# Inverting the delta rule's triangular blocks as two 16x16 halves with matmuls between them

## The chip, the cores and the metric

The kernel runs on one core of one Trainium2 chip. The metric is the device time of one execution in microseconds (us), as the median of several runs. One further execution is taken with the hardware profiler, and all rows below come from it.

## The reference, cut to what matters

A small vision tower runs over 32 images of 36 patches each (1,152 tokens of width 128, in nine tiles of 128 tokens). It has a patch embedding, an attention layer, a routed layer with 64 experts, then the delta-rule attention that the change touches, and a routed layer with 8 experts. The delta rule is a recurrence over the 32 images (`slen` is 32 here), for each patch position and each of 8 heads:

```python
def step(W, inp):
    qt, kt, vt, bt = inp
    v_old = jnp.einsum('bhd,bhde->bhe', kt, W)
    delta = bt * (vt - v_old)
    W = W + jnp.einsum('bhd,bhe->bhde', kt, delta)
    out = jnp.einsum('bhd,bhde->bhe', qt, W)
    return (W, out)
_, out = jax.lax.scan(step, W0, (q, k, v, beta))
```

The kernel does not run the recurrence. For one patch position and head the 32 deltas obey a linear system with a unit lower triangular 32x32 matrix, made of the keys' products k_i.k_j. So it inverts that matrix and multiplies the scaled values by the inverse. A tile holds four patch positions of 32 images, which gives 4 x 8 such matrices in a tile.

## The kernel before, in words

No scheduler is involved. Each engine has a function of its own (`@block.tensor`, `@block.scalar`, `@block.gpsimd`, `@block.vector`), written in the order in which that engine runs, and semaphores (`wait_ge`, `then_inc`) tie the engines together. TensorE, VectorE and ScalarE are called PE, DVE and ACT.

The nine tiles go through the delta rule in three groups (`GROUPS`): tiles 0 to 2, 3 to 5 and 6 to 8. A group has 16 slots, i = 0 to 15, two for each of the 8 heads (queries, keys). In a slot PE makes the features (`project_features`, L743 and L744), ACT takes both relu parts (L1186, L1187), and DVE multiplies them (`product`, L1801). After each head PE makes the products of the keys (`gram`, L760), and ACT copies them (`copy_gram`). Two buffers of PSUM alternate, so PE can start the features of slot i only when DVE is done with slot i-2.

After its 16 slots a group's matrices are solved, spread over the slots of the next group:

- `group_scales`, `decayed_gram` (L1855, L1857): DVE scales the products and masks them to strictly lower triangular.
- `to_lanes` (L1868): DVE transposes, so that each of 128 x 8 matrices lies in a lane.
- `solve_rows` (L1876, L1878): steps j = 1 to 30 of an elimination in the lanes, each of one multiplication and one addition over j x (31-j) elements a lane. The table `STEPS` says which slot runs which steps.
- `from_lanes` (L1885): DVE transposes the inverses back; the semaphore `solved` tells PE.

Then each tile goes through `solve_all` (PE, L803: 32 matmuls of 32x32 by 32x64, the inverse times the scaled values), `delta_of` (ACT copy, L1207, L1208), `outputs` (PE, L823; then DVE, and ACT for `ACT_HALVES`, divide by the denominator), `outputs_T` (PE, L833; ACT copy), `project` (PE, L839 and L841), and a layer norm (`add_projected`, `norm_affine`, `last_norm` on DVE, with the root on GpSimd). For tiles 0 to 2 these are put in the slots of the third group by `output_step`. For tiles 3 to 8 they stand written out after the slots; this is called the tail below. The tail ends where PE starts `shared_up` (L877), the first matmuls of the last layer.

In the tail before, DVE mixes the steps of the last group (tiles 6 to 8) with the outputs of tiles 3, 4 and 5.

SP loads the last layer's three weight blocks of 2 MB: w1 after `unsort_ps`, w3 when all nine tiles are solved (`e_ps`), w2 when all are projected (`y_ps`).

Of the kernel before, what the change touches and what calls it, by code (L numbers as in the profile page):

```python
# [48 lines left out]
CONST = [("ident", 128), ("maskimg", PI), ("maskU", 32), ("maskT", 32), ("triS", 128), ("triI", 128),  # L49
# [17 lines left out]
def vit_kernel(nc, A, out, stop=99, dbg=None):  # L67
    with ExitStack() as ctx:
# [77 lines left out]
        inverse_T = solved.rearrange("p (q t) -> p q t", t=32)  # L146
# [5 lines left out]
        gk4, lower = sb("gk4", [128, NH * 128]), sb("lower", [128, NH * 128])  # L152
        ov_wd, ov_wu = gk4, lower
        lower3 = lower.rearrange("p (s t) -> p s t", t=32)
        term = k64.rearrange("p a b -> p (a b)")
        PLACE = [0, 0, 0, 0, 1, 2, 0, 1, 2]
        delta = [by_head(t) for t in (rk.rearrange("p a b -> p (a b)")[:, 0:NH * 65], regW[:, 12440:12960], regW[:, 12960:13480])]
        outs = [regW[:, 15024:15536], regW[:, 9344:9856], regW[:, 9856:10368]]
        outT = [key.rearrange("p a b -> p (a b)")[:, 0:512], regW[:, 10368:10880], regW[:, 13480:13992]]
# [24 lines left out]
        def sems(*names):  # L184
            for n in names:
# [11 lines left out]
             "xT_ps", "xT_done", "scores_ready", "solved", "e_ps", "delta_done",  # L197
# [58 lines left out]
        E_BANK = [7, 7, 7, 7, 0, 7, 3, 1, 0]  # L256
        O_BANK = [(3, 4), (3, 4), (3, 4), (3, 4), (1, 2), (0, 7), (4, 3), (2, 1), (7, 0)]
# [4 lines left out]
        for g in range(3):  # L262
            if g:
                UNITS += [("sum", g - 1, 1)]
            for h in range(NH):
# [3 lines left out]
                if h == 4:  # L269
# [4 lines left out]
        STEPS = [{3: (1, 3), 4: (3, 6), 5: (6, 9), 6: (9, 11), 7: (11, 13), 8: (13, 15), 9: (15, 17), 10: (17, 19), 11: (19, 21),  # L274
# [7 lines left out]
        ACT_HALVES = {3: (0, 1), 4: (0, 1), 5: (0, 1), 6: (1,), 7: (1,), 8: (1,)}  # L282
# [24 lines left out]
        def _(sp):  # L307
# [25 lines left out]
            if stop > 3:  # L333
# [34 lines left out]
        def _(pe):  # L368
# [419 lines left out]
            def solve_all(b):  # L788
                g = GROUP[b]
                pe.wait_ge(S["solved"], g + 1)  # L790
# [3 lines left out]
                if b == 4:  # L794
                    pe.wait_ge(S["unit_used"], len(UNITS))
                elif b >= 6:
                    pe.wait_ge(S["ot_done"], b - 2)
                else:
                    upto(pe, "delta_done", min(b, 4))
                for h in range(NH):  # L800
                    o = E_BANK[b] * 512 + h * 64
                    for p in BLOCKS:
                        last = nc.tensor.matmul(ps[p, o:o + 64], inverse_T[p, (b - GROUPS[g][0]) * NH + h, :], rhs_v[b % 6][p, h, :],  # L803
                                                start=True, stop=True)
                last.then_inc(S["e_ps"], 1)

            def outputs(b):
# [8 lines left out]
                elif b == 4:  # L816
                    pe.wait_ge(S["gram_used"], 3 * NH)
                elif b >= 6:
                    pe.wait_ge(S["y_done"], b - 2)
                for h in range(NH):  # L820
# [60 lines left out]
            def output_step(g, i):  # L881
                c, k = divmod(i - 3, 5)
                if g == 2 and c >= 0:
                    if k == 0 and c:
                        project(c - 1)
                    if k == 0:
                        solve_all(c)
                    elif k == 2:
                        outputs(c)
                    elif k == 4:  # L890
                        outputs_T(c)
# [43 lines left out]
            solve_all(3)  # L935
            solve_all(4)
            outputs(3)
            solve_all(5)
            outputs(4)
            outputs_T(3)  # L940
            outputs(5)
            project(3)
            outputs_T(4)
            project(4)
            outputs_T(5)
            project(5)
            solve_all(6)
            solve_all(7)
            outputs(6)
            solve_all(8)  # L950
# [81 lines left out]
        def _(act):  # L1032
# [163 lines left out]

            def copy_sums(g, half):
# [3 lines left out]
                nc.scalar.activation(sumsT[:], unit_at(n, 0, 384), ACT.Copy).then_inc(S["sums_copied"], 1)  # L1201

# [37 lines left out]

            tokens_T(0)
            for g in range(3):
                for h in range(NH):
                    if g and h == 0:
                        copy_sums(g - 1, 1)
                    relu_parts(g, h, 0)
                    if g and h == 0:
                        copy_gram(g - 1, NH - 1)
                    if g == 0 and h == 1:
                        tokens_T(1)  # L1250
                    if g == 0 and h == 2:
                        act.wait_ge(S["beta_ps"], 1)
                        nc.scalar.activation(beta[:], bank(XT_BANK[1], NT * NH).rearrange("p (t h) -> p t h", h=NH),
                                             ACT.Sigmoid).then_inc(S["beta_done"], 1)
                    relu_parts(g, h, 1)
# [6 lines left out]
                    if g == 2:  # L1262
                        for i in (2 * h, 2 * h + 1):
                            c, k = divmod(i - 3, 5)
                            if c >= 0 and k == 0:
                                delta_of(c)
                            elif c >= 0 and k == 4:
                                outputs_T(c)
            copy_sums(2, 1)
            copy_gram(2, NH - 1)  # L1270
            outputs_T(2)
            delta_of(3)
            delta_of(4)
            delta_of(5)
            scale_outputs(3)
            outputs_T(3)
            scale_outputs(4)
            outputs_T(4)
            scale_outputs(5)
            outputs_T(5)  # L1280
            delta_of(6)
# [65 lines left out]
        def _(pool):  # L1347
# [44 lines left out]
            unsort(0)  # L1392
            for b, k in NORMS:
# [745 lines left out]
```

## Time and profile before

| | |
|---|---|
| median of 3 runs | 571.24 us (569.32 to 574.08) |
| the profiled execution's own time | 572.11 us |
| its span, first to last instruction | 570.2 us |
| mean granted TensorE clock | 0.94 of full |
| slots of group two (tiles 3 to 5) | 299 to 348 us |
| slots of group three (tiles 6 to 8), with tiles 0 to 2 solved and put out | 348 to 410 us |
| tail: tiles 3 to 8 | 410 to 463.5 us |
| last layer | from 463.5 us |

Busy times are shares of these stretches. An engine that is busy for nearly the whole of a stretch bounds it; where none is, waits between engines do. A PE record's end is modelled, so the distance from one start to the next says more about a PE pass than its length.

### The profile page before, as it was taken

To read this page: it belongs to the slowest core of one execution; us is meant where nothing else is said; L and a number is where in the kernel's file an instruction comes from. 1 tells how busy PE (TensorE), PEld (TensorE's weight loads), DVE (VectorE), ACT (ScalarE), POOL (GpSimd) and SP (SyncE) were. 2 spreads that over 40 slices of the span, in tenths; PEclk is the share of its full clock that TensorE was granted. 3 is DMA by queue.
4 is the path that set the end of the run, shared out by engine and by line. 5 is a ranking of instruction groups with operands and counts; after the bars stand their busy time and mean duration, and the time that the engine had idled before them with its cause. 6 is when DMAs were issued, how large, how long until landed. Compare 5 with 4: busy or idle time off the path is not lost.

```text
span 570.2 us, 12072 instructions
## 1 busy us (share of the span) xinstructions
PE 469.9 (82%) x4809; PEld 322.5 (57%) x4809; DVE 401.4 (70%) x1020; ACT 209.2 (37%) x435; POOL 45.8 (8%) x85
## 2 busy tenths in 40 slices
PE   7989778698658859599998787799654799999996
PEld 3555444357612229597654343456444667699996
DVE  0469997696759983736546998899999856324474
ACT  1136612255374414412543242334113453234520
POOL 0020021003000000012000000000010230100012
PEclk9999989999969978879999899989787799999999
DMA  8997000000030000000300000000000160000001
GB/s 261 433 393 166 1 1 2 0 1 2 2 111 0 1 1 2 1 2 18 132 2 1 1 2 1 2 3 2 1 4 1 39 260 1 1 1 1 2 1 43
DMA packets 5784, 27.07 MB, mean 47 GB/s; under 512 B 865, under 2 KB 3553, under 8 KB 4833
## 3 DMA queue, kind: packets, MB, share of 16 engines
q1 hardware_dynamic: 5728, 26.30, 13.1%
q8 instruction: 39, 0.64, 0.5%
q14 instruction: 17, 0.13, 0.1%
HBM read 25.70 MB, written 0.59 MB: 46 GB/s over the span
## 4 chain that ended last, share of the span: by engine, by line
DVE 40%; PE 40%; issue 10%; ACT 4%; DMA 2%; POOL 1%; SPq 1%; DVEq 1%; ACTq 0%; POOLq 0%
PE ps L636 6%; PE ps L1000 5%; DVE regA L1801 5%; DVE lower L1878 4%; DVE k L1876 4%; PE ps L743 4%; PE ps L621 3%; PE ps L744 3%; DVE regA L1749 3%; PE ps L1012 2%; PE ps L659 2%; DVE regA L1783 2%; DMA regA<-in_patches 2%; DVE HA L1425 2%; PE ps L965 1%
## 5 line engine op out<-in xcount | busy, mean ns | idle before, releaser
L1801 DVE SCALAR_TENSOR_TENSOR regA<-ps,regW 128x384 f32<-128x384 f32 x96 | 49.1, 553 | 15.8 <-ACT regW L1186 14.8
L743 PE MATMUL ps<-regW 128*128 128x384 f32 x96 | 43.1, 531 | 15.3 <-DVE regA L1801 13.0
L1186 ACT ACTIVATE regW<-ps 128x384 f32<-128x384 f32 x48 | 23.6, 492 | 73.3 <-PE ps L744 73.3
L1783 DVE COPY_PREDICATED regA<-masks,ps 128x768 f32<-128x768 uint8 x45 | 40.5, 1020 | 0.2 <-DVE ball L1770 0.2
L659 PE MATMUL ps<-ball,regW 128*128 x256 | 33.3, 294 | 8.8 <-DVE ball L1787 6.1
L744 PE MATMUL ps<-regW 128*128 128x384 f32 x96 | 40.0, 499 | 0.0
L659 PEld LDWEIGHTS ps<-ball,regW 128*128 128x128 f32 x256 | 32.2, 206 | 10.1 <-issue 10.0
L690 PE MATMUL ps<-ohs,regA 128*128 128x384 bf16 x96 | 25.1, 345 | 15.2 <-ACT ball L1157 9.8
L1144 ACT ACTIVATE ball<-ps 128x128 f32 x80 | 22.2, 278 | 38.1 <-PE ps L659 20.4
L2023 DVE TENSOR_TENSOR regA<-ps,regA 128x512 f32<-128x512 f32 x16 | 11.1, 692 | 34.2 <-ACT regA L1316 34.2
L1749 DVE COPY regA<-ps 128x128 f32 x64 | 18.7, 291 | 20.3 <-PE ps L659 11.9
L1878 DVE TENSOR_TENSOR lower<-lower,k 128x30 f32<-128x30 f32 (+14 forms) x90 | 30.0, 333 | 3.1
L743 PEld LDWEIGHTS ps<-regW 128*128 128x128 f32 x96 | 15.1, 193 | 29.0 <-DVE regA L1801 21.3
L1000 PE MATMUL ps<-ball,regW 128*128 x256 | 31.1, 275 | 0.5 <-issue 0.5
L1876 DVE TENSOR_TENSOR k<-lower 128x30 f32<-128x30 f32 (+14 forms) x90 | 29.8, 331 | 2.0
L1000 PEld LDWEIGHTS ps<-ball,regW 128*128 128x128 f32 x256 | 29.8, 192 | 1.1 <-issue 1.1
L1383 POOL TENSOR_TENSOR rstd<-rstd,mhalf 128x1 f32<-128x1 f32 x36 | 20.6, 572 | 121.2 <-DVE rstd L1722 97.1
L396 PE MATMUL ps<-zb,oneb 128*128 128x512 bf16 x120 | 28.8, 386 | 0.0
L621 PE MATMUL ps<-ball 128*128 128x384 bf16 x162 | 27.7, 326 | 0.1
L760 PEld LDWEIGHTS ps<-regA 128*32 128x32 f32 x1152 | 18.2, 113 | 15.9 <-issue 12.5
L744 PEld LDWEIGHTS ps<-regW 128*128 128x128 f32 x96 | 18.5, 193 | 13.1 <-issue 0.6
L1170 ACT ACTIVATE masks<-ball,cst 128x1152 uint8<-128x1152 f32 x15 | 18.7, 1254 | 19.2 <-DVE regA L1783 19.2
(305 smaller groups left out, 925.9 us busy)
## 6 DMA issues: line engine op xcount, KB each, us to landing
regW<-in_w SPq DMA_DIRECT2D x3, 2048.0 KB, 7.9
regW<-in_wd SPq DMA_DIRECT2D x1, 4096.0 KB, 18.9
regW<-in_wu SPq DMA_DIRECT2D x1, 4096.0 KB, 29.1
regA<-in_tab SPq DMA_DIRECT2D x2, 1024.0 KB, 18.8
regW<-in_qkw SPq DMA_DIRECT2D x1, 1544.0 KB, 6.2
regA<-in_patches SPq DMA_DIRECT2D x1, 1296.0 KB, 10.5
regA<-in_patches SPq DMA_DIRECT2D x1, 972.0 KB, 12.3
cst<-in_consts SPq DMA_DIRECT2D x1, 877.5 KB, 9.4
```

The lines of the kernel that those rows point to most:

```text
L396: nc.tensor.matmul(ps[:, o:o + 512], oneb[:], zb[:], start=True, stop=True)
L621: last = nc.tensor.matmul(ps[:, 1536 + g * 512:1536 + g * 512 + 384], parts[i][:, t * 128:(t + 1) * 128], perms[t % 4][:, g * 384:(g + 1) ...
L636: last = nc.tensor.matmul(ps[:, o:o + 128], unperm[s_][:, i * 128:(i + 1) * 128], yrows[:, s_, :], start=(s_ == 0), stop=(s_ == NT - 1))
L659: last = nc.tensor.matmul(ps[:, o:o + 128], wt, B[4][:, bass.ds(at[i], 128)], start=True, stop=True)
L743: nc.tensor.matmul(unit_at(n, 0, 384), w[:, HD + 1:TURNS], x, start=True, stop=True)
L744: post(nc.tensor.matmul(unit_at(n, 1, 384), w[:, 0:2 * HD], x, start=True, stop=True), "unit_ps")
L1000: last = nc.tensor.matmul(ps[:, o:o + 128], wt, B[4][:, bass.ds(starts[k % 4], 128)], start=True, stop=True)
L1749: done(dve, nc.vector.tensor_copy(B5u[:, bass.ds(at[i], 128)], ps[:, o:o + 128]), "upper_copied")
L1783: post(nc.vector.copy_predicated(dst, m[:, c * 384:(c + 1) * 384].unsqueeze(1).to_broadcast([128, 2, 384]), src), "tab_used")
L1801: ins = nc.vector.scalar_tensor_tensor(featT[:, r % 6, low, :, 0 if side else 33:32 if side else 65], unit_at(n, 1, 384).rearrange("p (c t ...
L1876: own(nc.vector.tensor_tensor(t, lower3[:, 0:j, j:j + 1].to_broadcast([128, j, n]), lower3[:, j:j + 1, j + 1:32].to_broadcast([128, j, n]) ...
L1878: own(nc.vector.tensor_tensor(rest_, rest_, t, ALU.add))
```

## The change

It does six things together.

1. The lanes invert only the two 16x16 diagonal halves of each matrix, both in one instruction (`pair16`; the second half lies 528 elements on). There are 14 steps in place of 30, each over 2 x j x (15-j) elements. The mask `maskU` drops the lower left 16x16 block.
2. PE couples the halves. `solve_all` becomes three passes of 32 matmuls each: `solve_firsts` (the inverses times the values), `cross` (the lower left block times minus the first half's result), and `solve_seconds` (the inverses times the values plus the cross term).
3. Between the passes stand copies: `copy_firsts` (ACT), and `add_crossed` (DVE, tiles 0 to 2 and 6 to 8), or, for tiles 3 to 5, a matmul by the identity that adds the values in PSUM, and `copy_crossed` (ACT).
4. The scale moves from the values to the inverses: `from_lanes` now waits for its own transpose and multiplies 768 elements a partition. `copy_lower_left` (ACT) keeps the right half of the block from `graw`, and its left half is zeroed once by GpSimd.
5. The steps of a tile stand in slots i = 5c+1 to 5c+4, and its transposition in slot 5c+6. In the tail `from_lanes(2)` comes ahead of the outputs of tiles 3 to 5 on DVE, and ACT scales only one half of those outputs.
6. Buffers move. The load of w1 now waits for `e_ps` too, like w3.

```diff
-        STEPS = [{3: (1, 3), 4: (3, 6), 5: (6, 9), 6: (9, 11), 7: (11, 13), 8: (13, 15), 9: (15, 17), 10: (17, 19), 11: (19, 21),
...
+        STEPS = {3: (1, 3)}
+        STEPS.update({i: (i - 1, i) for i in range(4, 16)})
...
-        ACT_HALVES = {3: (0, 1), 4: (0, 1), 5: (0, 1), 6: (1,), 7: (1,), 8: (1,)}
+        ACT_HALVES = {3: (1,), 4: (1,), 5: (1,), 6: (1,), 7: (1,), 8: (1,)}
...
-                sp.wait_ge(S["unsort_ps"], NT)
+                sp.wait_ge(S["e_ps"], NT)
                 load(w1, A["w1"], "in_ffn2")
-                sp.wait_ge(S["e_ps"], NT)
                 load(w3, A["w3"], "in_ffn2")
...
+            def cross(b):
+                g = GROUP[b]
+                pe.wait_ge(S["first_done"], b + 1)
+                pe.wait_ge(S["half_ready"], g + 1)
+                if b in ADDED_BY_PE:
+                    nc.tensor.matmul(bank(E_BANK[b]), I, homes[b % 6], start=True, stop=False)
+                for h in range(NH):
+                    o = E_BANK[b] * 512 + h * 64
+                    for p in BLOCKS:
+                        last = nc.tensor.matmul(ps[p, o:o + 64], lower_left[g % 2][p, b - GROUPS[g][0], h, :], firsts[b % 2][p, h, :],
+                                                start=b not in ADDED_BY_PE, stop=b not in ADDED_BY_PE or h == NH - 1)
+                last.then_inc(S["cross_ps"], 1)
+
+            def solve_seconds(b):
+                g = GROUP[b]
+                pe.wait_ge(S["cross_done"], b + 1)
...
             def output_step(g, i):
-                c, k = divmod(i - 3, 5)
+                c, k = divmod(i - 1, 5)
                 if g == 2 and c >= 0:
                     if k == 0 and c:
+                        outputs_T(c - 1)
+                    if k == 1 and c:
                         project(c - 1)
...
+                    if k < 4:
+                        (solve_firsts, cross, solve_seconds, outputs)[k](c)
...
+            def copy_firsts(b):
+                act.wait_ge(S["first_ps"], b + 1)
+                upto(act, "cross_ps", b - 1)
+                nc.scalar.activation(firsts[b % 2], by_head(bank(E_BANK[b])), ACT.Copy, scale=C["minus_first"]).then_inc(S["first_done"], 1)
...
                 for j in range(a, b):
-                    n, rest_ = 31 - j, lower3[:, 0:j, j + 1:32]
-                    t = term[:, 0:n * j].rearrange("p (s t) -> p s t", t=n)
+                    n, rest_ = 15 - j, pair16[:, :, 0:j, j + 1:16]
+                    t = term[:, 0:2 * n * j].rearrange("p (c s t) -> p c s t", c=2, t=n)
...
+                nc.vector.tensor_tensor(inverse_T[g % 2].rearrange("p (t h) x -> p t h x", h=NH),
+                                        solved[:, 0:768].rearrange("p (t h x) -> p t h x", h=NH, x=32),
+                                        hscs[:, a:b, 2, :].unsqueeze(3).to_broadcast([128, 3, NH, 32]),
+                                        ALU.mult).then_inc(S["inverse_ready"], 1)
+
+            def add_crossed(b):
+                dve.wait_ge(S["cross_ps"], b + 1)
+                upto(dve, "e_ps", b - 1)
+                nc.vector.tensor_tensor(crossed[b % 2], by_head(bank(E_BANK[b])), rhs_v[b % 6], ALU.add).then_inc(S["cross_done"], 1)
```

On PE, at the start of the tail, tiles 3 to 5 are solved before as follows (L803 is `solve_all`, L823 `outputs`, L785 the values, L833 `outputs_T`):

```order
L785 MATMUL ps<-vbw,regW 128x512
L803 MATMUL ps<-ohs,regW 32x64 x32
L803 MATMUL ps<-ball,regW 32x64 x32
L823 MATMUL ps<-rk,ball 32x65 x32
L803 MATMUL ps<-ball,regW 32x64 x32
L823 MATMUL ps<-regW,ball 32x65 x32
L833 MATMUL ps<-cst,regW 128x128 x4
L823 MATMUL ps<-regW,ball 32x65 x32
```

At the same place in the changed kernel (L807 is `solve_firsts`, L816 and L820 `cross`, L830 `solve_seconds`, L856 `outputs`):

```order
L807 MATMUL ps<-ohs,regW 32x64 x32
L807 MATMUL ps<-ball,regW 32x64 x32
L816 MATMUL ps<-ohs,cst 128x512
L820 MATMUL ps<-ball,regW 32x64 x32
L807 MATMUL ps<-ball,regW 32x64 x32
L816 MATMUL ps<-ball,cst 128x512
L820 MATMUL ps<-ball,regW 32x64 x32
L830 MATMUL ps<-ball,regW 32x64 x32
L816 MATMUL ps<-ball,cst 128x512
L820 MATMUL ps<-ball,regW 32x64 x32
L830 MATMUL ps<-ball,regW 32x64 x32
L856 MATMUL ps<-rk,ball 32x65 x32
```

Three passes of solving became nine and three additions, and the transpositions of tiles 3 to 5 no longer stand between the outputs.

On DVE the last group's inversion ends before like this (L1876 and L1878 are a step's multiplication and addition, L1895 and L1897 an output's denominator, L1885 the transposition back, L1906 the norm of tile 3):

```order
L1895 SCALAR_TENSOR_TENSOR hscs<-ps,hscs 128x4
L1897 RECIPROCAL hscs<-hscs 128x4
L1876 TENSOR_TENSOR k<-lower 128x108
L1878 TENSOR_TENSOR lower<-lower,k 128x27x4
L1876 TENSOR_TENSOR k<-lower 128x84
L1878 TENSOR_TENSOR lower<-lower,k 128x28x3
L1876 TENSOR_TENSOR k<-lower 128x58
L1878 TENSOR_TENSOR lower<-lower,k 128x29x2
L1876 TENSOR_TENSOR k<-lower 128x30
L1878 TENSOR_TENSOR lower<-lower,k 128x30
L1885 STREAM_TRANSPOSE regW<-lower 128x32x32
L1906 BN_STATS stats<-ps 128x6
```

In the changed kernel it ends like this (L1957 and L1959 are a step, L1964 the transposition, L1968 the scaling of the inverses, L1986 to L1991 the output of tile 3):

```order
L1957 TENSOR_TENSOR k<-lower 128x52
L1959 TENSOR_TENSOR lower<-lower,k 128x2x13x2
L1957 TENSOR_TENSOR k<-lower 128x28
L1959 TENSOR_TENSOR lower<-lower,k 128x2x14
L1963 MEMSET lower 128x32
L1964 STREAM_TRANSPOSE regW<-lower 128x32x32
L1968 TENSOR_TENSOR ball<-regW,hscs 128x768
L1986 SCALAR_TENSOR_TENSOR hscs<-ps,hscs 128x4
L1990 RECIPROCAL hscs<-hscs 128x4
L1991 TENSOR_TENSOR regW<-ps,hscs 128x256
```

The outputs of tiles 3 to 5 now stand behind the transposition and the scaling, where before they stood among the steps.

## Rows read from the trace of the kernel before

**Rows 1.** The page: busy us of each engine; the chain that ended last, by engine.

```profile
PE 469.9 (82%) x4809; PEld 322.5 (57%) x4809; DVE 401.4 (70%) x1020; ACT 209.2 (37%) x435; POOL 45.8 (8%) x85
DVE 40%; PE 40%; issue 10%; ACT 4%; DMA 2%; POOL 1%; SPq 1%; DVEq 1%; ACTq 0%; POOLq 0%
```

**Rows 2.** Windows by stage: length, busy us (count) by engine, granted clock, DMA, GB/s.

```profile
299.00:348.00 49.00, 39.29 (x496) 20.10 (x492) 41.17 (x99) 17.94 (x43) 0.00 (x0) 0.97 0.00 1
348.00:410.30 62.30, 51.12 (x960) 31.96 (x961) 56.33 (x151) 21.45 (x52) 3.11 (x6) 0.94 0.01 2
410.30:445.90 35.60, 19.98 (x435) 15.57 (x434) 32.82 (x96) 9.13 (x33) 2.10 (x4) 0.79 0.01 2
445.90:463.50 17.60, 15.26 (x441) 13.85 (x440) 11.81 (x55) 7.61 (x23) 6.30 (x13) 0.88 0.33 122
```

**Rows 3.** Timeline of PE: start us, length us; features; in brackets the wait ahead.

```profile
279.08 0.81 PE L743 MATMUL ps<-regW 128*128 128x384 f32 x2
...
299.20 0.91 PE L743 MATMUL ps<-regW 128*128 128x384 f32 x2
...
320.59 1.65 PE L743 MATMUL ps<-regW 128*128 128x384 f32 x2 [2.07 <-DVE regA L1801]
...
348.03 0.91 PE L743 MATMUL ps<-regW 128*128 128x384 f32 x2 [1.27 <-DVE regA L1801]
```

**Rows 4.** Timeline of DVE: steps of the elimination, 30 and 108 elements.

```profile
415.15 0.19 DVE L1876 TENSOR_TENSOR k<-lower 128x30 f32<-128x30 f32 x1
415.37 0.19 DVE L1878 TENSOR_TENSOR lower<-lower,k 128x30 f32<-128x30 f32 x1
...
416.66 0.27 DVE L1876 TENSOR_TENSOR k<-lower 128x108 f32<-128x108 f32 x1
```

**Rows 5.** Groups of instructions, 300 to 460 us: busy us, mean ns, idle before.

```profile
L1801 DVE SCALAR_TENSOR_TENSOR regA<-ps,regW 128x384 f32<-128x384 f32 x64 | 32.7, 553 | 5.3 <-ACT regW L1186 4.4
...
L785 PE MATMUL ps<-vbw,regW 128*128 128x512 f32 x18 | 10.4, 697 | 0.0
...
L1855 DVE TENSOR_TENSOR gk<-regW,hscs 128x768 f32<-128x768 f32 x3 | 2.9, 952 | 0.0
...
L1208 ACT ACTIVATE regW<-ps 128x512 f32<-128x512 f32 x4 | 2.4, 588 | 0.0
...
L1847 DVE TENSOR_TENSOR attw<-ps,hscs 128x512 f32<-128x512 f32 x2 | 1.4, 692 | 0.1
```

**Rows 6.** Timelines of DVE and PE in the tail, from its start to its end.

```profile
410.29 0.18 DVE L1828 TENSOR_SCALAR hscs<-ps 128x12 f32<-128x12 f32 x1
...
430.13 0.16 DVE L1895 SCALAR_TENSOR_TENSOR hscs<-ps,hscs 128x4 f32<-128x4 f32 x1
...
430.69 0.38 DVE L1876 TENSOR_TENSOR k<-lower 128x240 f32<-128x240 f32 x1
...
443.89 2.03 DVE L1885 STREAM_TRANSPOSE regW<-lower 128x1024 f32<-128x1024 f32 x1
...
447.58 1.93 PE L803 MATMUL ps<-attw,regW 32*32 32x64 f32 x64
...
459.81 0.49 PE L839 MATMUL ps<-HA,cst 128*128 128x128 f32 x2 [0.69 <-ACT regW L1223]
...
461.02 0.60 PE L833 MATMUL ps<-cst,regW 128*128 128x128 f32 x4
461.46 0.82 PE L851 MATMUL ps<-cst,HB 128*128 128x128 f32 x6
...
463.53 6.00 PE L877 MATMUL ps<-regA,tokw 128*128 128x384 f32 x16
```

**Rows 7.** Timeline of PE: one pass of 32 small matmuls (64 records), the next work.

```profile
360.06 1.09 PE L803 MATMUL ps<-attw,regW 32*32 32x64 f32 x64
361.09 0.91 PE L743 MATMUL ps<-regW 128*128 128x384 f32 x2
```

**Rows 8.** Timeline of PE: the last layer's first expert.

```profile
498.51 3.83 PE L1000 MATMUL ps<-ball,regW 128*128 x32 [0.47 <-issue]
```

**Rows 9.** The page's DMA issues: KB each, median us to landing.

```profile
regW<-in_w SPq DMA_DIRECT2D x3, 2048.0 KB, 7.9
```

More of the change, by code:

```diff
@@ L802, in solve_all @@
                     for p in BLOCKS:
-                        last = nc.tensor.matmul(ps[p, o:o + 64], inverse_T[p, (b - GROUPS[g][0]) * NH + h, :], rhs_v[b % 6][p, h, :],
+                        last = nc.tensor.matmul(ps[p, o:o + 64], inverse_T[g % 2][p, (b - GROUPS[g][0]) * NH + h, :], rhs_v[b % 6][p, h, :],
+                                                start=True, stop=True)
+                last.then_inc(S["first_ps"], 1)
+            def cross(b):
[13 more added lines that the diff above has]
+                pe.wait_ge(S["cross_done"], b + 1)
+                for h in range(NH):
+                    o = E_BANK[b] * 512 + h * 64
+                    for p in BLOCKS:
+                        last = nc.tensor.matmul(ps[p, o:o + 64], inverse_T[g % 2][p, (b - GROUPS[g][0]) * NH + h, :], crossed[b % 2][p, h, :],
                                                 start=True, stop=True)
@@ L934, in _ @@
             values(2, 1)
-            solve_all(3)
-            solve_all(4)
+            solve_firsts(3)
+            solve_firsts(4)
+            cross(3)
+            solve_firsts(5)
+            cross(4)
+            solve_seconds(3)
+            cross(5)
+            solve_seconds(4)
             outputs(3)
-            solve_all(5)
+            solve_seconds(5)
             outputs(4)
+            outputs(5)
+            solve_firsts(6)
+            solve_firsts(7)
             outputs_T(3)
-            outputs(5)
+            cross(6)
+            outputs_T(4)
+            cross(7)
             project(3)
-            outputs_T(4)
+            solve_firsts(8)
+            solve_seconds(6)
+            outputs_T(5)
             project(4)
-            outputs_T(5)
+            cross(8)
+            solve_seconds(7)
+            outputs(6)
             project(5)
[L947 to L950, printed above, removed]
+            solve_seconds(8)
             outputs(7)
@@ L1195, in copy_gram, with copy_lower_left @@
                                      ACT.Copy).then_inc(S["gram_used"], 1)
+            def copy_lower_left(g):
+                act.wait_ge(S["gram_used"], NH * (g + 1))
+                if g == 0:
+                    act.wait_ge(S["half_zero"], 1)
+                if g >= 2:
+                    act.wait_ge(S["cross_ps"], GROUPS[g - 2][1])
+                nc.scalar.activation(lower_left[g % 2][:, :, :, 16:32], graw[g % 2][:, :, :, 16:32], ACT.Copy).then_inc(S["half_ready"], 1)
             def copy_sums(g, half):
@@ L1248, in _ @@
                         copy_gram(g - 1, NH - 1)
+                    if g and h == 1:
+                        copy_lower_left(g - 1)
                     if g == 0 and h == 1:
@@ L1261, in _ @@
                         tokens_T(2)
[L1262 to L1268, printed above, removed]
             copy_sums(2, 1)
             copy_gram(2, NH - 1)
+            copy_lower_left(2)
             outputs_T(2)
+            copy_firsts(3)
+            copy_firsts(4)
+            copy_crossed(3)
+            copy_firsts(5)
+            copy_crossed(4)
             delta_of(3)
+            copy_crossed(5)
             delta_of(4)
@@ L1983, in _ @@
             last_norm(3)
+            outputs(6)
             norm_affine(5)
-            outputs(6)
             last_norm(4)
+            outputs(7)
             last_norm(5)
-            outputs(7)
             outputs(8)
```

120 lines of the change are left out of this document (75 added, 45 removed), and 3 rows, old and new, of the table STEPS.

## Prediction

> **What bounds the kernel now.** I read the page first. PE is busy for 82% of the span and DVE for 70%, and the chain that ended last lies on each of them for 40% [rows 1]. No single engine bounds the whole, so the question has to be asked by stage. The windows by stage answer it [rows 2]. In the slots of group two DVE is busy for 41.2 of 49.0 us and PE for 39.3. In the slots of group three DVE has 56.3 of 62.3 and PE 51.1. In the tail up to the last inverses DVE has 32.8 of 35.6, PE only 20.0. After them PE has 15.3 of 17.6. So DVE sets the pace in three of four stages, and the elimination steps are what it does beyond the slots' own work. The timeline shows how it reaches PE: PE waits up to 2.07 us for DVE's product before it may start the next features, and its clock suffers, since the pair of matmuls after that wait takes 1.65 us where 0.91 is usual [rows 3]. The tail's third stage has a granted clock of 0.79 [rows 2].
>
> **The steps on DVE.** A 30-element instruction takes 0.19 us and the next starts 0.22 after it; one of 108 elements takes 0.27, thus about 0.30 from start to start [rows 4]. That is 0.19 us plus 0.00105 us an element. Before, a group has 60 instructions over 9,920 elements a lane (twice the sum of j(31-j)): 11.4 + 10.4 = 21.8 us. After, it has 28 over 2,240 (twice the sum of 2j(15-j)): 5.3 + 2.4 = 7.7 us. **DVE loses 14.1 us a group.** No row has the new form with one more dimension; the bound is a price per inner row, but the trace's halves with 30 rows of one element and one row of 30 cost the same to 0.02 us, so I take none. What is added on DVE: the scaling of the inverses at 0.95 us (L1855 has the same 768 elements), with 0.1 for the wait on its own transposition, and `add_crossed` at 0.69 for six tiles (L1847) [rows 5].
>
> **Group two's slots.** From slot 3 on, nothing but a step (0.55 us) is left beside a product pair (2 x 0.553 us [rows 5]), so DVE needs some 1.6 us a slot. PE needs 1.8: in the first group, which has no steps, the features of slot 7 start at 279.08 and those of the next group at 299.20, 20.1 us later, and in the timeline PE's waits for DVE in between stay under 0.3 us [rows 3]. Up to slot 5 nothing changes except 1.3 us (slot 4's steps shrink from six instructions to two), since the scaling, masking and transposing that come first are the same. The features of slot 7, which waited for DVE's product of slot 5, started at 320.59 and now start at 319.3. Add 20.1: group three's first features start at 339.4 to 339.7, where they started at 348.03 [rows 3]. The transposition with the scaling (3.2 us) falls where the first group leaves DVE idle for 3.4 us. **Gain 8.3 us.** PE is the bound from then on.
>
> **Group three's slots.** The stretch from its first features to the first scaling of the tail took 410.29 - 348.03 = 62.3 us [rows 3, 6]. Group two's slots take 40.5 us by the above, of which 3.7 is waiting for DVE's scaling, masking and transposing. On top PE has the tiles 0 to 2. One pass of 32 small matmuls takes 1.03 us from its start to the next work's [rows 7]. There are now nine solving passes and three output passes (12 x 1.03 = 12.4), two transpositions at 0.44 and two projections at 1.21 (3.3) [rows 6]: 15.7 us. The last key products and two transpositions ahead of the scaling add 2, and about 2 of the 3.7 waited go, as the passes fill them. That gives 56.4. DVE has 56.3 - 14.1 + 1.0 + 2.1 = 45.3 us of work in it, so PE bounds. The copies of ACT and DVE between passes (0.59 and 0.69) [rows 5] stand a slot apart from the next pass, with 1.5 us of features between, except once: the first `add_crossed` stands behind the masking, and PE waits for it some 1 us, which is in the overlap above. **Gain 5.9 us**, and six more passes are paid in it.
>
> **The tail.** Let its start be the scaling at 410.29. Before, the last inverses are ready at 445.9, and `shared_up` starts at 463.53: 35.6 and 53.2 us after it [rows 2, 6].
> DVE now: 35.6 - 14.1 for the steps, - 1.7 for the denominators of three tiles (430.13 to 430.69, thus 0.56 each [rows 6]) that stand behind it now, + 1.05 for scaling: the inverses are ready at 20.9.
> PE meanwhile: it has room for tile 3's first pass at 4.7, and for the rest when the values of tiles 6 to 8 are scaled, at 6.7. Then come eleven passes (1.03 each) and three additions by the identity, each like a values matmul of 128x512 (1.0 for its two records at a full clock; 0.697 is the overlapping length of one) [rows 5]: 14.5, thus 21.2. Both ends meet.
> After that: what stood in the last 17.6 us, plus six passes (6.2), plus the transpositions and projections of tiles 3 to 5, which ran beside the elimination before (3 x 1.65 = 5.0) [rows 6]: 28.8. The tail is 21.2 + 28.8 = 50.0 us. **Gain 3.2 us.** Here is where most of the 14 us goes: PE's work, hidden under DVE before, is now exposed.
>
> **Smaller edits.** The load of w1 moves from the idle stretch near 268 us to a little before w2's. Now w1 and w3 go out when tile 8 is solved, and w2 when it is projected, which is about when `shared_up` starts (463.53 [rows 6]); the first expert is needed at 498.51 [rows 8], and both move together. A block takes 7.9 us [rows 9], so even if all three went out at `shared_up` they would take 24 of 35 us. Cover is 11 us; if it were gone PE would wait for the excess. GpSimd's zeroing and `copy_lower_left` (0.5 us of ACT, idle for over half of each stage [rows 2]) cost nothing. The half of the outputs that goes to DVE costs 3 x 0.45 us, inside the 28.8.
>
> **What I take off.** The sum is 8.3 + 5.9 + 3.2 = 17.4 us at an undisturbed clock. Two places keep waits of 1.5 to 2 us for PE: slots 5 to 7 of group two, and the outputs of tile 6 behind the norms of tiles 4 and 5 in the tail. After such a wait before, three items took 1.6 us too long, of which the row shows 0.74 [rows 3]. I take off 2 x 1.6, and forecast a gain of 14 us. The profiled execution took 572.11; 558.1 by it. The median stands 0.9 lower: **557 us**.
>
> **A rule against it.** In the second loop the next features start 1.03 us after a small pass, which is 64 records at 16 ns, with no gap to be seen [rows 7]. The Trainium skill (TensorEngine Tiling (Array Packing), Key Properties) says that a change of tiling mode drains TensorE. By that rule each added pass would cost more than its 1.03 us, and the gain would shrink to that of rival (c); the row has a change of shape on both sides inside its 1.03 us, so the trace does not bear a large price out.
>
> **The rivals.**
> (a) *The clock in the tail stays as before*, at 0.79. The pass at 447.58 took 1.93 us [rows 6] where 1.09 is usual [rows 7], a factor of 1.75. With some 38 us of PE passes in the tail, a fully low clock would add 27 less 6 of absorbed waits: 21 us. At 0.79 (four tenths of the time low) it is 8.5: 565.5 us. For it: waits of 1 to 2 us for ACT and DVE remain in the last part. Against it: the second loop ahead of the tail has no long wait left, and the passes of tiles 3 to 5 are dense.
> (b) *The low clock holds the whole tail*, and the three serial passes with their copies never fill PE enough: 557 + 21 = 578 us, slower than before. It decides from the point at which two thirds of the tail run low (14 of 21 us). Only the low rows at 0.79 in a stage where PE was busy for 56% speak for it.
> (c) *PE empties between large and small matmuls.* One price for that is the length of a short matmul, half of the 0.49 us of L839's two records [rows 6]: 0.2 us; the change adds 18 passes, each with a change of shape ahead and behind, so 36 x 0.2 = 7 us: 564 us. The 1.03 us of [rows 7] speaks against it.
> (d) *The handoffs in group three bind*: each of the three tiles waits some 2 us in the ring PE, ACT, PE, DVE, PE, and the second loop gains nothing: 563 to 565. DVE's 45.3 of 56.4 us speak against it, its uneven slots 2 to 4 for it.
> (e) *More is gained*: the tail needs only its own passes, 6.7 + 14.5 + 24, with no waits, and no clock loss appears: 8 us more, 549.
>
> **How the numbers follow.** Forecast (552 to 562): 0.56; (a) 0.15; (b) 0.04; (c) 0.04; (d) 0.09; (e) 0.12. About 1% (5.7 us) is what a measurement can tell from no change. Range 549 to 566: it takes in (e), (c), (d) and most of (a). Faster by over 1% (below 565.5): forecast, (c), (d), (e) and a third of (a), 0.87; within 1%: 0.09; slower: 0.04.
>
> **What would show it.** Right: about 40 us from the second group's first features to the third's, and 56 to the tail's scaling; 28 instructions of steps a group at 7.7 us; the inverses at 21 us into the tail and `shared_up` at 50; a granted clock over 0.9 in the tail; no wait at the last layer's first expert. Wrong: a step instruction well over 0.27 us, passes over 1.1 us at a full clock, waits for `first_done` or `cross_done` over 1 us in the slots, or a clock below 0.8 in the tail.

## The result, and the profile after

The changed kernel takes **567.1 us** (median of 14 runs, 564.8 to 571.4), against 571.6 for the kernel before (14 runs, 569.1 to 575.9) on the same chip. The ratio is 0.992, with a 95% interval of 0.990 to 0.995. So it is faster by 4.5 us, in the direction that was forecast, by a third of the 14 us forecast. The time lies outside the range of 549 to 566.

The page of the changed kernel: DVE's busy time fell by 30.9 us against [rows 1] and PE's rose by 11.1. The chain moved from DVE to PE, and "issue" keeps its 10% of it. The last row is the queue that brings instructions: packets, MB, share.

```profile
PE 481.0 (85%) x5961; PEld 333.6 (59%) x5967; DVE 370.5 (66%) x936; ACT 215.3 (38%) x438; POOL 47.8 (8%) x86
...
PE 51%; DVE 28%; issue 10%; ACT 4%; DMA 2%; POOL 1%; SPq 1%; DVEq 1%; ACTq 0%; POOLq 0%
...
q8 instruction: 48, 0.79, 0.6%
```

Windows by stage, as in [rows 2] (length, busy us and count by engine, clock, DMA, GB/s): group two's slots, group three's, the tail up to the last inverses, and two parts after them.

```profile
298.60:339.00 40.40, 36.30 (x497) 19.46 (x493) 29.28 (x72) 17.84 (x43) 0.00 (x0) 1.00 0.01 2
339.00:397.10 58.10, 54.84 (x1348) 35.34 (x1345) 43.73 (x117) 24.27 (x58) 3.11 (x6) 1.00 0.01 3
397.10:420.30 23.20, 17.77 (x548) 12.38 (x550) 21.34 (x53) 5.80 (x12) 2.31 (x3) 0.85 0.01 3
420.30:435.00 14.70, 9.63 (x515) 8.49 (x515) 3.62 (x16) 5.62 (x18) 0.00 (x0) 1.00 0.02 4
435.00:458.60 23.60, 18.76 (x594) 16.79 (x594) 13.15 (x56) 8.66 (x25) 6.77 (x14) 1.00 0.46 179
```

The fourth row is the odd one. DVE has 3.6 us of work in 14.7 and ACT 5.6, yet PE is busy for only 9.6 at a full clock. Nobody seems to hold it up.

The timeline of PE by stages (start, length; the wait ahead in brackets) answers to [rows 3]. The last row is where `shared_up` starts, 463.53 in [rows 6].

```profile
298.64 0.91 PE L745 MATMUL ps<-regW 128*128 128x384 f32 x2
...
318.73 0.91 PE L745 MATMUL ps<-regW 128*128 128x384 f32 x2 [0.78 <-DVE regA L1882]
...
339.00 0.91 PE L745 MATMUL ps<-regW 128*128 128x384 f32 x2
...
395.31 0.89 PE L762 MATMUL ps<-regA 128*32 128x65 f32 x48 [0.92 <-DVE regA L1882]
...
458.64 6.00 PE L910 MATMUL ps<-regA,tokw 128*128 128x384 f32 x16
```

The timeline of DVE around the tail's start (L1964 and L1968 are the transposition and scaling of inverses, L1909 the tail's first scaling), and the last inverses:

```profile
396.08 2.12 DVE L1964 STREAM_TRANSPOSE regW<-lower 128x1024 f32<-128x1024 f32 x1
398.24 0.96 DVE L1968 TENSOR_TENSOR regW<-regW,hscs 128x768 f32<-128x768 f32 x1
399.12 0.16 DVE L1909 TENSOR_SCALAR hscs<-ps 128x12 f32<-128x12 f32 x1
...
412.20 0.27 DVE L1957 TENSOR_TENSOR k<-lower 128x112 f32<-128x112 f32 x1
...
419.02 0.96 DVE L1968 TENSOR_TENSOR ball<-regW,hscs 128x768 f32<-128x768 f32 x1
```

| stage | before | after | gain | forecast |
|---|---|---|---|---|
| up to group two's features | 299.2 | 298.6 | 0.6 | 0 |
| group two | 48.8 | 40.4 | 8.5 | 8.3 |
| group three, to the tail's scaling | 62.3 | 60.1 | 2.1 | 5.9 |
| tail, to `shared_up` | 53.2 | 59.5 | -6.3 | 3.2 |
| last layer | 106.7 | 106.8 | -0.1 | 0 |

Group two gave what was forecast. The tail lost 6 us where 3 were to be gained. Its two causes stand in the timeline of PE:

```profile
406.06 1.93 PE L807 MATMUL ps<-ball,regW 32*32 32x64 f32 x64 [4.24 <-DVE sgT L1928]
407.92 2.07 PE L816 MATMUL ps<-ohs,cst 128*128 128x512 f32 x2
409.93 1.93 PE L820 MATMUL ps<-ball,regW 32*32 32x64 f32 x64
...
412.87 1.12 PE L816 MATMUL ps<-ball,cst 128*128 128x512 f32 x2
...
420.20 1.01 PE L856 MATMUL ps<-rk,ball 32*32 32x65 f32 x57 [1.19 <-issue]
...
423.76 1.96 PE L856 MATMUL ps<-ball 32*32 32x65 f32 x121 [1.55 <-issue]
...
427.26 1.02 PE L807 MATMUL ps<-attw,ball 32*32 32x64 f32 x58 [1.47 <-issue]
...
431.17 1.10 PE L820 MATMUL ps<-ball,regW 32*32 32x64 f32 x64 [1.34 <-issue]
...
449.75 0.63 PE L866 MATMUL ps<-cst,regW 128*128 128x128 f32 x4 [1.74 <-ACT regW L1277]
```

First, PE waits 4.24 us for the scaled values, and its next passes take 1.9 us where 1.1 is usual, at the lower of its two clocks. Second, from 420 on PE stops **in the middle of a pass**, for "issue", which is no engine's fault. The restarts lie 3.5 us apart (420.20, 423.76, 427.26), with 128 or so matmul records and as many weight loads between them, thus 256 instructions. There are eight such stops, 7.65 us in all (four more of 0.71, 0.51, 0.28 and 0.60); before, the whole tail had 1.9 us of them. The queue that brings instructions agrees. This is its view for 419 to 436 us, GB/s in 40 slices and then packets, MB, share:

```profile
GB/s 0 0 0 0 0 39 0 0 0 0 0 0 0 39 0 0 0 0 0 0 0 0 39 0 0 0 0 0 0 0 0 39 0 0 0 0 0 0 0 39
...
q8 instruction: 5, 0.08, 2.0%
```

Five packets of 16 KB in 17 us, evenly spaced, as many as there are stops in it. The windows above give the same count: in 420.30 to 435.00 PE has 515 matmuls and 515 weight loads, 4.0 blocks of 256 in 14.7 us, one in 3.65. In group three's slots it has 10.5 blocks in 58.1 us, one in 5.5, and no stop stands there.

### The profile page after: what moved, and what is told of

Read it like the earlier page. It is cut to its first block, busy times and chain, and to the rows that moved or that the text cites. A ratio compares the mean times of both kernels' runs of the same rounds, so it can differ in the third digit from the quotient of the medians.

```text
span 565.4 us, 14332 instructions
## 1 busy us (share of the span) xinstructions
PE 481.0 (85%) x5961; PEld 333.6 (59%) x5967; DVE 370.5 (66%) x936; ACT 215.3 (38%) x438; POOL 47.8 (8%) x86
## 4 chain that ended last, share of the span: by engine, by line
PE 51%; DVE 28%; issue 10%; ACT 4%; DMA 2%; POOL 1%; SPq 1%; DVEq 1%; ACTq 0%; POOLq 0%
PE ps L638 7%; PE ps L1043 5%; PE ps L745 5%; PE ps L623 5%; PE ps L746 4%; DVE regA L1830 3%; PE ps L1055 2%; PE ps L661 2%; PE ps L762 2%; DVE regA L1882 2%; DVE regA L1864 2%; DMA regA<-in_patches 2%; DVE HA L1506 2%; PE ps L820 2%; PE ps L807 2%
## 5 line engine op out<-in xcount | busy, mean ns | idle before, releaser
L745 PE MATMUL ps<-regW 128*128 128x384 f32 x96 | 42.4, 524 | 5.6 <-DVE regA L1882 3.2
L1229 ACT ACTIVATE regW<-ps 128x384 f32<-128x384 f32 x48 | 23.6, 492 | 61.8 <-PE ps L746 61.8
L661 PE MATMUL ps<-ball,regW 128*128 x256 | 33.6, 295 | 8.8 <-DVE ball L1868 6.1
L1864 DVE COPY_PREDICATED regA<-masks,ps 128x768 f32<-128x768 uint8 x45 | 40.5, 1041 | 0.2 <-DVE ball L1851 0.2
L746 PE MATMUL ps<-regW 128*128 128x384 f32 x96 | 38.8, 486 | 0.0
L2115 DVE TENSOR_TENSOR regA<-ps,regA 128x512 f32<-128x512 f32 x16 | 11.1, 692 | 34.2 <-ACT regA L1394 34.2
L746 PEld LDWEIGHTS ps<-regW 128*128 128x128 f32 x96 | 18.2, 190 | 12.7
L1230 ACT ACTIVATE regW<-ps 128x384 f32<-128x384 f32 x48 | 23.3, 485 | 0.0
L762 PE MATMUL ps<-regA 128*32 128x65 f32 x1152 | 21.3, 222 | 0.9 <-DVE regA L1882 0.9
```

The source lines that it names most:

```text
L661: last = nc.tensor.matmul(ps[:, o:o + 128], wt, B[4][:, bass.ds(at[i], 128)], start=True, stop=True)
L745: nc.tensor.matmul(unit_at(n, 0, 384), w[:, HD + 1:TURNS], x, start=True, stop=True)
L746: post(nc.tensor.matmul(unit_at(n, 1, 384), w[:, 0:2 * HD], x, start=True, stop=True), "unit_ps")
L762: last = nc.tensor.matmul(ps[32 * b:32 * b + 32, o:o + 65], f[:, s_, c, 0:32], f[:, s_, c, :], start=(s_ == 0), stop=(s_ == 1))
L1864: post(nc.vector.copy_predicated(dst, m[:, c * 384:(c + 1) * 384].unsqueeze(1).to_broadcast([128, 2, 384]), src), "tab_used")
```

## Experiments

Each ratio below is to the kernel before, run on the same chip as the experiment; it took 572.1 to 572.8 us there, against 571.6 beside the changed kernel. The changed kernel was not run again, so a difference from its 567.1 us compares two chips and can be off by about 1 us.

**Theory A**: PE's instructions come in blocks of 256, one some 3.5 us after another. A pass is 128 of them and runs in 1.03 us, so back-to-back passes use up a block in 2.1 us and, once no further block stands ready, wait. **Theory B**: the stops are handoffs between engines that the profile does not name.

### 1. More passes in one place

After the last tile's third pass the same pass is issued 16 more times, with all its 64 columns, and with 16.

```diff
+                for h in [*range(NH)] * (16 if b == 8 else 0):
+                    ...
+                        last = nc.tensor.matmul(ps[p, o:o + W], inverse_T..., crossed[b % 2][p, h, 0:W],
+                                                start=True, stop=True)
```

> The last tile's third solving pass is followed by 16 further copies of itself, 32 matmuls each of 32x32 by 32x64, with no semaphore between them; the results are only written again. Theory A (PE's instructions are supplied in blocks of 256, one in about 3.5 us): 16 passes are 2,048 instructions, so they take about 28 us, with an unexplained gap of 1.4 to 1.7 us after each 256, and the whole kernel grows by 25 to 29 us. Theory B (the gaps in the tail are handoffs between engines that the profile does not name): nothing is waited for here, so 16 passes at 1.03 us take 16.5 us.

> The same 16 copies, but each matmul writes 16 columns in place of 64, so that the number of instructions is the same and the array's work is a quarter. The 16 columns are written again with the same values. Theory A: the same 28 us as with 64 columns. Theory B: less than with 64 columns, 5 to 12 us.

Measured: 595.1 us with W = 64 and 596.1 with W = 16 (one run each), 28 and 29 above the changed kernel, as A expected. In the timeline of PE with 64 columns the copies wait for no engine and stop all the same:

```profile
453.21 1.99 PE L835 MATMUL ps<-ball 32*32 32x64 f32 x128 [1.74 <-issue]
456.67 1.99 PE L835 MATMUL ps<-ball 32*32 32x64 f32 x128 [1.47 <-issue]
460.39 1.99 PE L835 MATMUL ps<-ball 32*32 32x64 f32 x128 [1.74 <-issue]
464.12 1.99 PE L835 MATMUL ps<-ball 32*32 32x64 f32 x128 [1.74 <-issue]
```

With 16 columns (timeline, then the window of 459 to 473 us with its clock of 0.50):

```profile
449.52 1.26 PE L835 MATMUL ps<-ball 32*32 32x16 f32 x128 [2.45 <-issue]
453.24 1.90 PE L835 MATMUL ps<-ball 32*32 32x16 f32 x128 [2.47 <-issue]
457.25 1.90 PE L835 MATMUL ps<-ball 32*32 32x16 f32 x128 [2.10 <-issue]
461.25 1.90 PE L835 MATMUL ps<-ball 32*32 32x16 f32 x128 [2.10 <-issue]
...
459.00:473.00 14.00, 6.70 (x459) 6.27 (x455) 0.00 (x0) 0.00 (x0) 0.00 (x0) 0.50 0.01 4
```

From the restart at 449.5 to that at 475.3 (475.6) there are seven blocks: 3.69 us each with 64 columns, 3.73 with 16. A quarter of the columns and half the clock change nothing, nor does the clock by itself: the first of these blocks ran at the full clock (1.00 up to 450.7), in 1.26 us, and the next restart still came 3.72 us after its start. B falls: there is nobody to hand over to, and its 16.5 us is 11 short. In such a stretch **a pass costs 1.85 us, not 1.03**.

What A leaves open is how many instructions stand ready when such a stretch begins. In the changed kernel PE runs 520 of them, two blocks, from 412.87 to 418.7 without a stop, faster than one in 3.5 us. No run here isolates this reserve.

### 2. Small passes, or large matmuls, added one by one

The third pass of tiles 3 to 8 issued twice; or one large matmul ahead of each of these passes.

```diff
-                for h in range(NH):
+                for h in [*range(NH)] * (2 if b >= 3 else 1):
```

```diff
+                if b >= 3:
+                    nc.tensor.matmul(bank(E_BANK[b]), I, homes[b % 6], start=True, stop=True)
```

> Tiles 3 to 8 run the matmuls of their third solving pass twice (6 passes and 768 instructions more, results the same). Theory A: 768 instructions are three more blocks, 10.5 us, less the waits of 3.4 us at the tail's end that they partly fill: 7 to 10 us more than the changed kernel. Theory B: 6 x 1.03 = 6 us, less what the existing gaps of 8 us absorb: 0 to 5 us.

> At the same six places one whole-array matmul of 128x512 is put ahead of the pass (1.0 us of PE each, 4 instructions; the pass writes over it). Theory A: PE's work fits into the gaps in which it waits for instructions, so 6 us more of work cost 0 to 3 us. Theory B: as in twice_small, since the added PE time is the same; the two kernels differ by less than 1 us.

Measured: 576.7 us (ratio to before 1.012, 1.004 to 1.021) for the small ones, 9.5 more than the changed kernel; 569.0 (0.995, 0.993 to 0.998) for the large ones, 1.9 more. The waits of PE in the tail with the passes doubled (what PE waited for: us in all, times, longest):

```profile
PE ps L856 <- issue: 5.6, 4, 2.0
PE ps L830 <- issue: 4.3, 5, 1.5
PE ps L807 <- DVE sgT L1928: 4.2, 1, 4.2
PE ps L807 <- issue: 1.5, 1, 1.5
PE ps L820 <- issue: 1.3, 1, 1.3
```

The stops are now 12.7 us, 5.1 more: each pass costs 1.6 us (9.5 / 6; the tail in the profile is 9.3 us longer), of which 0.85 is waiting for instructions. With the large matmuls, of about 1 us each (the next work after such a one, 403.31 in experiment 3, starts 1.06 later), three stops are left of the eight in the timeline:

```profile
423.21 2.03 PE L858 MATMUL ps<-ball 32*32 32x65 f32 x127 [0.68 <-issue]
...
426.80 0.21 PE L858 MATMUL ps<-ball 32*32 32x65 f32 x1 [1.56 <-issue]
...
430.50 0.27 PE L807 MATMUL ps<-tokw,ball 32*32 32x64 f32 x2 [1.59 <-issue]
```

Together 3.8 us instead of 7.65. Six microseconds of added work cost two: the rest went into time that PE had spent waiting for instructions. A expects that. B expected the two kernels within 1 us of each other; on one chip they are 7.6 us apart.

### 3. The wait for the scaled values

The other loss starts with the wait of 4.24 us. Either DVE scales the tail's values ahead of its masking and transposing (first diff), or PE is kept busy during the wait by 18 spare matmuls (second).

```diff
             group_scales(2)
+            scaled_values(2, 0)
+            scaled_values(2, 1)
             decayed_gram(2)
             to_lanes(2)
-            scaled_values(2, 0)
-            scaled_values(2, 1)
```

```diff
             solve_firsts(3)
+            for _ in range(18):
+                nc.tensor.matmul(bank(3), oneb[:], zb[:], start=True, stop=True)
```

> In the tail DVE scales the values of tiles 6 to 8 right after the group's scales, ahead of the masking and the transposition to lanes, so they are done some 4 us earlier and PE does not wait 4.2 us for them. Theory A (supply of instructions, this wait, and the low clock behind it each hold their own share of the tail): PE's passes start 4 us earlier and at a full clock; shared_up comes 3 to 6 us earlier, the supply gaps stay. Rival (the tail is set by the inverses of tiles 6 to 8, which come no earlier): less than 1 us.

> 18 spare matmuls of 128x512 in bfloat16 (0.21 us each) stand in the 4.2 us in which PE waits for the scaled values; their result is not used. If the low granted clock behind that wait costs by itself: it does not fall, the four items that took 6.8 us take 4.1, and the kernel is 1.5 to 3 us faster. If the low clock is hidden behind the inverses or the supply of instructions: within 0.7 us.

Measured: **560.7 us** with the values first (ratio to before 0.978, 0.975 to 0.982) and 564.2 with the wait filled (0.987, 0.983 to 0.991). PE's timeline with the values first:

```profile
402.28 1.10 PE L807 MATMUL ps<-ball,regW 32*32 32x64 f32 x64 [0.17 <-DVE sgT L1928]
403.31 1.13 PE L816 MATMUL ps<-ohs,cst 128*128 128x512 f32 x2
...
406.29 1.13 PE L816 MATMUL ps<-ball,cst 128*128 128x512 f32 x2
...
453.07 6.00 PE L910 MATMUL ps<-regA,tokw 128*128 128x384 f32 x16
```

The four items from 402.28 to 406.29 take 4.0 us; the same four took 6.8 in the changed kernel (406.06 to 412.87), so the low clock cost 2.8. The tail, counted from its scaling at 399.41, is 53.7 us instead of 59.5. That is 2.8 for the clock and 3.0 for the wait (4.24 less 0.17, less 1.11 that PE waits for the last inverses instead). The stops for "issue" stayed, at 7.3 us in all. The 560.7 is a median of four runs from 558.5 to 563.3 us.

With the wait filled the clock is at its upper level too, in this window and PE's timeline:

```profile
397.00:420.00 23.00, 19.71 (x708) 13.45 (x711) 20.22 (x56) 5.50 (x12) 2.30 (x3) 1.00 0.01 4
...
403.91 1.09 PE L807 MATMUL ps<-ball,regW 32*32 32x64 f32 x64 [0.28 <-DVE sgT L1930]
...
408.26 0.31 PE L807 MATMUL ps<-ball,regW 32*32 32x64 f32 x6 [0.30 <-issue]
```

Yet its tail is only 1.1 us shorter in the profile (396.92 to 455.31, 58.4). The median is 2.9 below the changed kernel's, but in the profile 2.2 us of the gain lie ahead of the tail, where nothing was changed, so these four runs don't show what the filling is worth. Two things take the 2.8 us of the clock back. The stops begin at 408 instead of 420, and up to 427 us they are 5.8 us where the changed kernel has 4.2 in the same stretch. Later PE waits 2.21 us where it waited 1.74, and the clock is low from 446.6 to 450.0. Why the stops begin as early as that stays open, since with the values first, at a full clock too, they begin at 413.5. Experiment 5 has a plainer case: there PE's wait is 2.16 us, the clock behind it stays full, and the first pass starts as late in the tail as in the changed kernel (6.8 and 6.9 us behind the scaling).

```profile
406.09 1.09 PE L808 MATMUL ps<-ball,regW 32*32 32x64 f32 x64 [2.16 <-DVE sgT L1929]
```

The 2.8 us of the low clock are gone, the stops grew from 7.65 to 9.9 us, and the tail is 58.8 instead of 59.5. So **the two losses are not a sum**: what the low clock no longer takes, the supply of instructions takes for the most part.

### 4. Tile 6's outputs ahead of the norms

At the tail's end PE waits 1.74 us for the output of tile 6 (449.75 above), which DVE handles behind the norms of tiles 3 to 5. This moves it ahead of them.

```diff
             add_crossed(8)
+            outputs(6)
             add_projected(5)
             norm_affine(4)
             last_norm(3)
-            outputs(6)
```

> DVE handles the output of tile 6 ahead of the norms of tiles 4 and 5. If PE's waits of 1.7, 1.0 and 0.7 us at the tail's end come from that queue: 1 to 3 us faster. If not: no change.

> values_first and output6_first together. By theory A their gains add, since they lie in different parts of the tail: 4 to 8 us faster than the changed kernel, thus near 560 us. If the supply of instructions takes over as the only bound, the second gain shrinks: 3 to 5 us.

> The kernel with both orders changed (values scaled first in the tail, outputs of tile 6 ahead of the norms), once more with more rounds, since its time (562.6, from 559.7 to 565.3) and its profiled span (557.8) disagree. If the order of tile 6's outputs is worth nothing, as alone (566.9 against 567.1), it takes what the values alone take, 560 to 561. If it costs, 562 or more; if it pays, 559 or less.

Measured: alone 566.9 (ratio to before 0.990, 0.987 to 0.993), the same as the changed kernel. The wait of 1.74 is gone, and a stop for "issue" of 1.03 us stands three items on. Together with the values first: 562.6 (0.984, 0.979 to 0.989) and again 562.1 (0.981, 0.978 to 0.983). The profiled execution has a span of 557.8 both times, 3.6 below that with the values alone. Of these, 1.6 are a low clock in the last layer in the latter's profile, and 2.0 and 2.3 a shorter tail (51.6 and 51.4 instead of 53.7). The medians don't follow: 562.6 and 562.1 against 560.7. By the last expectation 562 or more would mean that the order costs; with ranges that overlap (559.7 to 565.3 and 559.7 to 562.7 against 558.5 to 563.3) these runs show neither a gain nor a cost.

### 5. The transposition ahead of the tail

Of the third group's miss I blamed the 3.1 us of transposition and scaling that stand between the last products and the tail's scaling (396.08 to 399.12). DVE idles in slots 12 to 15, so the steps of these slots are pulled together and the inverses finished in slot 13.

```diff
+        EARLY = {**STEPS, 11: (10, 12), 12: (12, 14), 13: (14, 15)}
...
+                    if g == 2 and i == 13:
+                        from_lanes(1)
```

> The changed kernel, but the second group's elimination ends two slots earlier: slots 11 and 12 take two steps, slot 13 the last, and the transposition and scaling of the inverses (2.12 and 0.96 us in the changed kernel's trace) follow in slot 13, where DVE idles, instead of behind slot 15's products. Theory L: these 3.1 us are the part of the third group's stretch that the forecast left out; they stand alone between the last products and the tail's scaling. The stretch from the group's first features to that scaling falls from 60.1 to 57 to 58 us, and the kernel takes 564 to 565.5. Rival M: TensorE bounds the stretch, the transposition only pushes the products of slots 14 and 15 back, and TensorE waits for them by as much: 59.5 us or more, and 567 within 1.

> Both edits in the tail's favour: the second group's inverses finished in slot 13 and the tail's value scaling ahead of its masking and transposing. If L holds and the last inverses (21 us after the tail's scaling) still set when the last three passes start, this gains 2 to 3 us on the kernel with the values alone (560.7): 558 to 559. If supply of TensorE's instructions sets the pace from the tail's start on, the earlier start is eaten by longer gaps, and it takes 560 to 561.

Measured: alone 566.2 (0.989, 0.985 to 0.993), the same within its interval; with the values first 564.9 (0.985, 0.981 to 0.988), above the 0.978 (0.975 to 0.982) of the values alone and outside both expected times, 558 to 559 and 560 to 561. There DVE waits 3.0 us for PE's values (2.39 and 0.63), and the scaling of the last inverses starts 22.9 us behind the tail's scaling (402.55 to 425.42) instead of 19.8 (399.41 to 419.20). This profile also reaches the tail 3.1 us later. The timeline of DVE at the tail's start, and PE's two waits for products (from its own timeline):

```profile
399.25 0.17 DVE L1910 TENSOR_SCALAR hscs<-ps 128x12 f32<-128x12 f32 x1 [1.64 <-PE ps L782]
```

```profile
394.08 1.54 PE L774 MATMUL ps<-regA 128*32 128x384 f32 x16 [0.60 <-DVE regA L1883]
...
397.41 0.89 PE L763 MATMUL ps<-regA 128*32 128x65 f32 x48 [1.79 <-DVE regA L1883]
```

My theory (L) falls. DVE now reaches the scaling early and waits 1.64 us for PE, which had to wait 2.4 us for the products that the transposition pushed back. The stretch is 59.9 us (339.39 to 399.25) instead of 60.1. So DVE's path, shorter by 3.1 us, was not the only one that ended there: PE's is as long within 0.2 us. The rival M of the expectation holds.

### 6. The values first in the kernel before

This asks whether the order of experiment 3 pays without the change too.

```diff
             group_scales(2)
+            scaled_values(2, 0)
+            scaled_values(2, 1)
             decayed_gram(2)
             to_lanes(2)
             solve_rows(1, 5)
-            scaled_values(2, 0)
-            scaled_values(2, 1)
```

> The kernel before, with the tail's value scaling moved ahead of its masking, transposing and first four steps. Theory: in the kernel before the last inverses (35.6 us after the tail's scaling) end every wait of the tail, so when the values are scaled matters little: 571 to 573, the same. Rival: the early start of TensorE pays there too, by its clock or by passes done early: 3 us or more faster, 569 or less; the 6 us of the changed kernel would then not belong to its shorter elimination.

Measured: 573.7 us, ratio 1.001 (0.999 to 1.003): no difference. In its profile DVE waits 2.04 and 0.63 us for PE's values, and the transposition of the last inverses starts 36.2 us behind the tail's scaling instead of 33.6. The last inverses end the tail's long waits, so the tail becomes longer, 55.9 instead of 53.2. The same edit is worth 6 us in the changed kernel and nothing here. That the longer elimination is the reason fits, but this edit also pushed the elimination back, so it isn't shown alone.

## Why the prediction missed

- **Steps on DVE: right.** Instructions of 112 elements take 0.27 us, 28 instructions a group, and the last inverses are ready at 419.98, 20.9 us after the tail's scaling, as worked out.
- **Group two: right**, 8.5 us against 8.3, with 40.4 us from features to features.
- **A pass at 1.03 us: right only between features.** In group three it is 1.03 to 1.05 at every pass, and no stop for "issue" stands there. In a slot a pass has 1.5 us of large matmuls beside it.
- **Group three: mis-sized.** The step said 56.4 us; it is 60.1. Its own terms (40.5 + 15.7 + 2 - 2) add up to 56.2, so up to the last key products (395.31) PE was allowed 54.2; it needed 56.3. Waits of group two's slots were 4.1 us, and the passes were to absorb 2 of them; they absorbed 0.9. The transpositions and projections took 3.75 us from start to start, not 3.3. Some 0.5 us of this stretch is not assigned. From the last key products to the scaling it took 3.8, not 2.
- **The tail: the step that failed** is "eleven passes (1.03 each) and three additions ...: 14.5, thus 21.2", and after it "plus six passes (6.2) ...: 28.8". Its price came from [rows 7], a single pass among features, and was used for passes that stand back to back. The three-tile chain ended at about 26.5 instead of 21.2, with 2.7 of stops and 2.8 of low clock. The rest took 33, with 4.9 of stops. Of the 7.65 us of stops, 1.5 stood already in the last 17.6 us of the tail before (0.40 and 1.09), which the forecast carried over. So 50.0 + 6.15 + 2.8 is 59.0; 59.5 was measured. That these stops are a matter of supply is shown by experiments 1 and 2; what is left, about half a us, is not assigned.
- **Clock.** I took off 3.2 us at two named places. In group two there was no loss: the clock is 1.00, and the wait in slot 7 is 0.78 us where 2.07 stood [rows 3]. In the tail the loss came from a wait that the forecast had in its own sum ("for the rest when the values of tiles 6 to 8 are scaled, at 6.7") and mis-sized. With tile 3's first pass at 4.7 it leaves 1.0 us. The pass started 1.6 us behind the scaling (400.73), so PE waited 4.24 us.
- **The rivals.** (a), (c) and (d) gave 565.5, 564 and 563 to 565, the nearest times, by causes that are not those found, so their nearness is luck. For (a) the clock was low for 5.5 us of the tail's passes and cost 2.8, not 8.5, and it was 1.00 after the inverses. (Its own factor of 1.75 over 38 us gives 28.5, not 27.) Against (c), passes of one shape alone stop in the same way in experiment 1, and in group three a pass with a change of shape on both sides takes 1.03 to 1.05. The excess belongs to the number of passes in a row. Against (d), PE's waits in group three are 3.2 us in all, and between passes only the first `add_crossed` is waited for, 0.89 us.
- **The load of w1: right.** The last layer takes 106.8 us against 106.7.

What should have warned: before, the tail already had stops for "issue" of up to 1.09 us in the middle of a pass, 1.9 us in all, just where passes stood together. It also had the wait for the scaled values, with a pass of 1.79 us behind it:

```profile
419.31 1.79 PE L803 MATMUL ps<-ball,regW 32*32 32x64 f32 x64 [3.28 <-DVE sgT L1847]
...
456.61 0.76 PE L823 MATMUL ps<-regW,ball 32*32 32x65 f32 x37 [1.09 <-issue]
```

Row L1000 in [rows 8] shows a stop too. I read the stops as noise. The Trainium skill (Runtime: NRT & Kernel Launch, Instruction fetch mechanics) says that instructions are refilled in blocks of 256 while the engine runs, and that the cost of crossing a block is mostly hidden. The first half agrees with the restarts 256 instructions apart. For the second the trace decides: hidden in the slots, 0.3 to 2.5 us a block in dense small passes.

## What to carry to other kernels

Count PE's instructions and not only its columns: where many small matmuls stand together, take the price from a dense stretch, and look for waits for "issue" inside a pass. Small passes belong between large matmuls: six large ones of 1.06 us added among them cost 1.9 us. When a change takes the longest task off one engine, put what the other engine now waits for first in its order: here this gave 560.7 us, 2.2% less than before (1.8 to 2.5%), where the change alone gave 0.8%. In the kernel before the same order gave nothing, so read the waits again after the change.

## What the runs showed of the hardware

- A block of 256 PE instructions came every 3.7 us when they ran dense (3.69 and 3.73 over seven blocks), whether a matmul had 64 columns at the full clock or 16 at half of it; the queue carried one packet of 16 KB for each.
- After a wait of 4.24 us PE ran 5.5 us at the lower clock (1.2 GHz), which cost 2.8 us. With matmuls in the wait, with the wait shortened to 0.17 us, and in one profile with a wait of 2.16 us, the granted clock was 1.00 behind it.
